# Grouped-query attention in tiles of 4 heads x 32 queries, with two 64-row score products side by side

**Profiler page.** One profiled execution on the slowest core, in us unless ns is written; L12 is line 12 of the kernel. 1 busy time (PEld: TensorE's weight loads), 2 busy tenths in 40 slices (PEclk: granted clock), 3 DMA queues, 4 the chain that ended last, 5 costly groups with the idle time before them and its releaser, 6 DMA issues. The chain is left out here.

```text
span 5564.9 us, 94109 instructions
## 1 busy us (share of the span) xinstructions
PE 4532.7 (81%) x32180; PEld 3220.3 (58%) x32180; DVE 3229.0 (58%) x10586; ACT 3025.2 (54%) x6487; POOL 361.5 (6%) x491
## 2 busy tenths in 40 slices
PE   6877777777777878728199999999799999997998
PEld 4555555555555555627066666666455555566775
DVE  5777777777777777500355555555444444444444
ACT  5777777777777677303055555555355555553222
POOL 0000000000000000041511111111100000000000
PEclk9889999999999898669599999999899999997999
DMA  0000000000000001012100000000000000000001
GB/s 14 10 8 9 9 9 9 9 9 9 9 9 9 9 9 45 1 57 77 44 1 0 0 0 0 0 0 0 3 5 5 4 4 4 4 4 16 0 0 30
DMA packets 115156, 61.76 MB, mean 11 GB/s; under 512 B 50848, under 2 KB 108960, under 8 KB 114976
## 3 DMA queue, kind: packets, MB, share of 16 engines
q1 hardware_dynamic: 108960, 46.23, 3.3%
q0 software_dynamic: 6016, 13.64, 0.8%
HBM read 26.06 MB, written 18.87 MB: 8 GB/s over the span
## 5 line engine op out<-in xcount | busy, mean ns | idle before, releaser
L568 ACT ACTIVATE s_root<-s_dist,ones 128x1024 f32<-128x1024 f32 x720 | 797.8, 1113 | 551.5 <-PE s_dist L490 548.0
L639 DVE BATCH_NORM_STATS2 s_st<-s_w 128x6 f32<-128x512 f32 (+7 forms) x2048 | 791.5, 446 | 344.2 <-ACT s_w L575 341.2
L490 PE MATMUL s_dist<-s_step_hi,ident_h 128*128 128x512 f16 (+7 forms) x2048 | 381.9, 307 | 492.2 <-DVE s_step_hi L655 491.9
L575 ACT ACTIVATE s_w<-s_root 128x512 f32<-128x512 f32 x1152 | 661.8, 621 | 18.3
L1467 ACT ACTIVATE mla_att<-mla_scores,mla_peak 128x128 f32<-128x128 f32 (+1 forms) x1024 | 340.3, 429 | 473.5 <-DVE mla_peak L1539 473.5
L1477 ACT ACTIVATE gqa_attT<-gqa_scores 128x512 f32<-128x512 f32 x384 | 208.4, 594 | 585.8 <-PE gqa_scores L1430 585.8
L490 PEld LDWEIGHTS s_dist<-s_step_hi,ident_h 128*128 128x128 f16 x2048 | 160.2, 104 | 632.5 <-DVE s_step_hi L655 591.3
L1539 DVE TENSOR_REDUCE mla_peak<-mla_scores 128x4 f32<-128x1024 f32 (+1 forms) x192 | 234.8, 1223 | 489.4 <-PE mla_scores L1420 489.4
L1467 ACT ACTIVATE gqa_att<-gqa_scores,gqa_peak 128x128 f32<-128x128 f32 (+1 forms) x1024 | 417.1, 443 | 22.3 <-DVE gqa_peak L1539 22.3
L1762 PE MATMUL mla_scores<-mla_kM,mla_qT 128*128 128x512 f32 x768 | 383.6, 622 | 13.1 <-DMA mla_kM<-mla_kT 13.1
L1539 DVE TENSOR_REDUCE gqa_peak<-gqa_scores 128x4 f32<-128x1024 f32 (+1 forms) x192 | 235.0, 1224 | 255.9 <-PE gqa_scores L1420 255.9
(11 more groups left out here) (241 smaller groups left out, 8213.3 us busy)
## 6 DMA issues: line engine op xcount, KB each, us to landing
s_qM<-s_qT SPq DMA_DIRECT2D x512, 8.0 KB
mla_kM<-mla_kT SPq DMA_DIRECT2D x512, 8.0 KB
slots<-s_slot_zeros SPq DMA_DIRECT2D x8, 640.0 KB, 6.1
s_rows<-slots SPq DMA_DIRECT2D x40, 128.0 KB, 2.2
done<-s_res POOLq DMA_DIRECT2D x40, 128.0 KB, 2.2
s_xin<-in_L_attn_x SPq DMA_DIRECT2D x32, 128.0 KB, 2.3
s_xres<-in_L_attn_x SPq DMA_DIRECT2D x32, 128.0 KB, 2.2
s_w<-in_L_ffn_W SPq DMA_DIRECT2D x16, 256.0 KB, 3.4
```

The costliest lines, as they stand in the source:

```text
L490: last = pe.matmul(interleaved(dist[s], mu)[:, at:at + keys, :], identity[:, :], broadcast_middle(values[:, unit:unit + 2], keys), start=F ...
L568: act.activation(root[s][:, :], dist[s][:, :], ACT.Abs_reciprocal_sqrt, bias=c["ones"][:, 0:1])\
L575: act.activation(w[s][:, part], root[s][:, part], ACT.Square).then_inc(w_ready[s], 1)
L639: last = dve.bn_stats(st[s][:, unit:unit + 2, :].rearrange("p h c -> p (h c)"), w[s][:, at:at + 2 * keys_of(b)])
```

**Timings so far.**

| | before |
|---|---|
| measured time, median of 3 runs | 5568.58 us |
| the profiled execution, its own time | 5566.52 us |
| its span | 5564.9 us |
| TensorE matmul (PE) | 4532.7 us, 81% of the span, 32180 instructions |
| TensorE weight load (PEld) | 3220.3 us, 58% |
| VectorE (DVE) | 3229.0 us, 58% |
| ScalarE (ACT) | 3025.2 us, 54% |
| GpSimd (POOL) | 361.5 us, 6% |
| mean granted clock of TensorE | 0.929 |

**Computes.**

```python
def _L1_attn_ref(x, Wq, Wk, Wv, Wo):
    HQ, HKV, HD = (16, 4, 64)
    G = HQ // HKV
    b, t, _ = x.shape                          # 32, 256, 128
    q = (x @ Wq).reshape(b, t, HKV, G, HD)
    k = (x @ Wk).reshape(b, t, HKV, HD)
    v = (x @ Wv).reshape(b, t, HKV, HD)
    scores = jnp.einsum('bqhgd,bkhd->bhgqk', q, k) / jnp.sqrt(jnp.float32(HD))
    causal = jnp.tril(jnp.ones((t, t), bool))
    attn = jax.nn.softmax(jnp.where(causal, scores, NEG), axis=-1)
    ctx = jnp.einsum('bhgqk,bkhd->bqhgd', attn, v).reshape(b, t, HQ * HD)
    return ctx @ Wo
...
x = _layernorm(x + _L1_attn_ref(x, L1_attn_Wq, L1_attn_Wk, L1_attn_Wv, L1_attn_Wo), axis=-1)
```

**Change tried.** The stage gets a function of its own, `quad_stage`. A score tile is now 4 heads of one key group x 32 queries (128 rows), and the 256 queries are 8 blocks of 32; block b takes (b+1) x 32 keys. Blocks are paired to chunks of 256 key columns, (7), (0, 6), (1, 5), (2, 4), and (3) with 128, so an element has five chunks in place of six. The contraction runs over 64 rows: key groups 0 and 1 have their head dimensions on partitions 0 to 63, groups 2 and 3 on 64 to 127, and their products go to the two row halves of the array and to separate PSUM banks. The keys are not padded with zeros any more and one of two K projections goes. The mask covers the last 32 columns of each unit. The values of a paired block whose keys begin in the middle of 128 rows come from shifted copies of V, made by six DMAs of SBUF to SBUF per element. ScalarE makes 32 exponentials per element as before, of 32 to 256 columns each; TensorE is released to transpose after each bank of a chunk. The first attention and this stage get semaphores that are cleared and freed behind them, with a barrier of all engines. In `softmax_stage`, which is kept for the latent attention, a constant is renamed and nothing else.

```diff
+QUAD_ROWS = [(7,), (0, 6), (1, 5), (2, 4), (3,)]
+STEPS = len(QUAD_ROWS)
+SLOTS2 = 2
+
+
+def quad_width(j):
+    return P if QUAD_ROWS[j] == (3,) else N
+
+
+def quad_columns(j):
+
+    rows = QUAD_ROWS[j]
+    at = 0
+    for r in reversed(range(len(rows))):
+        yield r, rows[r], at, keys_of(rows[r])
+        at += keys_of(rows[r])
...
+def quad_stage(nc, ctx, sems, name, X, kept, centre, scale, second_scale, stats, c, kind):
...
+    scores = [ps(f"scores{s}", [P, 1024]) for s in range(SLOTS2)]
+    heads = [ps(f"heads{s}", [P, 512]) for s in range(SLOTS2)]
+    work = [ps(f"work{s}", [P, 512]) for s in range(WORK)]
...
+    def slot(u, j):
+        return (u * STEPS + j) % SLOTS2
...
+    def column(j, mu, q, at):
+        return mu * 512 + q * quad_width(j) + at
...
+            def spread(n, u, i, first=False, last=False):
+
+                sp.wait_ge(job_read, projected(n))
+                if k["spread"]:
+                    k["spread"](sp, u)
+                for x in range(3):
+                    low_rows = (3 - x) * QB
+                    sp.dma_start(vX[u][0:low_rows, 2 + 2 * x, :, :], vX[u][0:low_rows, 1, :, :])\
+                        .then_inc(v_spread[u], 16)
+                    sp.dma_start(vX[u][low_rows:P, 3 + 2 * x, :, :], vX[u][0:P - low_rows, 0, :, :])\
+                        .then_inc(v_spread[u], 16)
...
+            def weigh(n, u, i, j):
+
+                s = slot(u, j)
+                pe.wait_ge(attT_ready[s], (used(i, u, j) + 1) * 2)
+                if not never(i, u, j):
+                    pe.wait_ge(heads_read[s], used(i, u, j))
+                if j == 0:
+                    pe.wait_ge(v_spread[u], (i + 1) * 16 * 6)
+                terms = []
+                for half in range(quad_width(j) // P):
+                    for r, b, at, keys in quad_columns(j):
+                        if half * P < at + keys and (half + 1) * P > at:
+                            mixed = half and len(QUAD_ROWS[j]) > 1
+                            values = 2 + 2 * (6 - QUAD_ROWS[j][1]) + (1 - r) if mixed else half
+                            terms.append((half, r, values))
+                for x, (half, r, values) in enumerate(terms):
+                    for q in range(2):
+                        for mu in range(2):
+                            at = column(j, mu, q, half * P)
+                            last = k["weigh"](pe, heads[s], r, mu, q, vX[u][:, values, :, :], attT[s][:, at:at + P],
+                                              x == 0)
+                return last
+
+            def score(n, u, i, j):
+                s = slot(u, j)
+                if j == 0:
+                    pe.wait_ge(job_read, projected(n))
+                    if k["spread"]:
+                        pe.wait_ge(k["spread_done"][u], (i + 1) * k["spread_count"])
+                for x, (r, b, at, keys) in enumerate(quad_columns(j)):
+                    for q in range(2):
+                        for mu in range(2):
+                            dims = slice(mu * 64, mu * 64 + 64)
+                            to = column(j, mu, q, at)
+                            pe.matmul(scores[s][:, to:to + keys], k["queries"](u, q, b)[dims, :],
+                                      k["keys"](u, q)[dims, 0:keys], start=(x == 0 and q == 0), stop=False,
+                                      tile_position=(mu * 64, 0), skip_group_check=True)
+                ends = [(at + keys) // QB - 1 for r, b, at, keys in quad_columns(j)]
+                width = quad_width(j)
+                step = ends[-1] - ends[0] or 1
+                for mu in range(2):
+                    out = scores[s][:, mu * 512:mu * 512 + 2 * width].rearrange("p (q e k) -> p q e k", q=2, k=QB)
+                    out = out[:, :, ends[0]:ends[-1] + 1:step, :]
+                    last = pe.matmul(out, c["minus_ident_bf"][:, :],
+                                     far[:, :].unsqueeze(1).unsqueeze(1).to_broadcast([P, 2, len(ends), QB]),
+                                     start=False, stop=True, skip_group_check=True)
+                last.then_inc(scored[s], 1)
+
+            def turn(n, u, i, j):
+                s = slot(u, j)
+                width = quad_width(j)
+                for mu in range(2):
+                    pe.wait_ge(att_ready[s], used(i, u, j) * 2 + mu + 1)
+                    for at in range(mu * 512, mu * 512 + 2 * width, P):
+                        last = pe.transpose(scores[s][:, at:at + P], att[s][:, at:at + P], c["ident"][:, :])
+                    last.then_inc(turned[s], 1)
+
+            def body(n, u, i, first=False, last=False):
+                for j in range(STEPS):
+                    if exists(j, SLOTS2, first):
+                        weigh(*behind(n, u, i, j, SLOTS2))
+                    score(n, u, i, j)
+                    run_step(n, u, i, j, first, last, job, ["take"])
+                    if exists(j, SLOTS2 - 1, first):
+                        turn(*behind(n, u, i, j, SLOTS2 - 1))
+                    run_step(n, u, i, j, first, last, job, ["other"])
+                if last:
+                    for j in range(STEPS, STEPS + SLOTS2):
+                        weigh(n, u, i, j - SLOTS2)
+                        if j < STEPS + SLOTS2 - 1:
+                            turn(n, u, i, j - SLOTS2 + 1)
+                    run_tail(job)
...
+            def exponentials(n, u, i, j):
+                s = slot(u, j)
+                act.wait_ge(peak_ready[s], used(i, u, j) + 1)
+                for mu in range(2):
+                    for q in range(2):
+                        for r, b, at, keys in quad_columns(j):
+                            at = column(j, mu, q, at)
+                            unit = k["unit"](r, mu, q)
+                            last = act.activation(att[s][:, at:at + keys], scores[s][:, at:at + keys], ACT.Exp,
+                                                  bias=peak[s][:, unit:unit + 1], accum_out=total[s][:, unit:unit + 1])
+                    last.then_inc(att_ready[s], 1)
+
+            def copy(n, u, i, j):
+                s = slot(u, j)
+                for mu in range(2):
+                    part = slice(mu * 512, mu * 512 + 2 * quad_width(j))
+                    act.wait_ge(turned[s], used(i, u, j) * 2 + mu + 1)
+                    act.activation(attT[s][:, part], scores[s][:, part], ACT.Copy).then_inc(attT_ready[s], 1)
+
+            def body(n, u, i, first=False, last=False):
+                for j in range(STEPS):
+                    if exists(j, SLOTS2 - 1, first):
+                        copy(*behind(n, u, i, j, SLOTS2 - 1))
+                    exponentials(n, u, i, j)
+                if last:
+                    copy(n, u, i, STEPS - 1)
...
+            def peaks(n, u, i, j):
+                s = slot(u, j)
+                dve.wait_ge(scored[s], used(i, u, j) + 1)
+                width = quad_width(j)
+                for x, (r, b, at, keys) in enumerate(quad_columns(j)):
+                    source = scores[s][:, :].rearrange("p (m x) -> p m x", m=2)[:, :, 0:2 * width]\
+                        .rearrange("p m (q k) -> p m q k", q=2)[:, :, :, at:at + keys]
+                    last = dve.tensor_reduce(k["by_unit"](peak[s], r), source, AX.X, ALU.max, negate=True)
+                last.then_inc(peak_ready[s], 1)
+
+            def sums(n, u, i, j):
+
+                s = slot(u, j)
+                units = 4 * len(QUAD_ROWS[j])
+                dve.wait_ge(att_ready[s], (used(i, u, j) + 1) * 2)
+                dve.reciprocal(rinv[s][:, 0:units], total[s][:, 0:units]).then_inc(rinv_ready[s], 1)
+
+            def body(n, u, i, first=False, last=False):
+                for j in range(STEPS):
+                    if exists(j, SLOTS2 - 1, first):
+                        sums(*behind(n, u, i, j, SLOTS2 - 1))
+                    peaks(n, u, i, j)
+                    if j == 0 and not last:
+                        if not first:
+                            dve.wait_ge(rows_kept, n)
+                        normalise_rows(n + 1, 1 - u)
+                    run_step(n, u, i, j, first, last, job)
+                if last:
+                    sums(n, u, i, STEPS - 1)
+                    run_tail(job)
...
 def gqa(dram):
...
-        kT = [sb(f"kT{u}", [P, HKV, 2, N]) for u in range(2)]
-        v = [sb(f"v{u}", [P, 2, HKV * HD]) for u in range(2)]
-        oT = [sb(f"oT{u}", [P, PAIRS, N]) for u in range(2)]
-
-        rsumsT = [sb(f"rsumsT{b}", [P, 4 * P]) for b in range(2)]
+
+        qT = [sb(f"qT{u}", [P, 2, BLOCKS, 4, QB]) for u in range(2)]
+        kT = [sb(f"kT{u}", [P, 2, N]) for u in range(2)]
+        vX = [sb(f"vX{u}", [P, 8, HKV, HD]) for u in range(2)]
+        oT = [sb(f"oT{u}", [P, GROUPS, N]) for u in range(2)]
+        rsumsT = [sb(f"rsumsT{s}", [P, 4 * P]) for s in range(SLOTS2)]
...
             def dve_part(dve, w, u):
-                for r in range(2):
-                    rows_of = slice(r * HD, (r + 1) * HD)
```

(175 more changed lines are left out.)

205 lines of the change are left out of this document (202 added, 3 removed).

**Estimate beforehand.** TensorE was taken to bound the grouped-query stage; its work falls to about 27 us per element, but with chain waits 31 us was expected against 38.1: 7 x 32 = 225 us less, predicted 5,345 us, range 5,265 to 5,450.

**Outcome.** Faster: a run takes 5.2% less time than it did.

| | before | after |
|---|---|---|
| measured time, median | 5562.3 us (4 runs) | 5270.37 us (4 runs, 5254.96 to 5287.05) |
| ratio | | 0.9483, 95% interval 0.9458 to 0.9508 |
| span of the profiled execution | 5564.9 us | 5285.5 us |
| TensorE busy | 4532.7 us, 81% | 4246.7 us, 80% |
| VectorE / ScalarE busy | 3229.0 / 3025.2 us | 3097.2 / 2936.3 us |

What follows compares the result with a forecast made beforehand.

Steps and rivals of the forecast that it cites:

- Main cause: Grouped-query attention stage: TensorE is the bound, busy 385.43 of 400 us; its work falls by 9 to 10 us per element.
- Scores: Score products on TensorE: 11.9 us per element falls to about 4.5, nearer 5.5 with narrow products; saving taken as 5.5.
- Mask: Mask products on TensorE: 2.7 us per element, shrinking to 32 columns per unit, 2.0 us less.
- K projection and transposes: TensorE per element: one K projection of four passes goes, 1.0 us, and twelve of 48 transposes, about 1.3 us.
- Weighing the values: Weighing on TensorE: same columns in twice as many instructions, roughly even.
- the light steps wait on the chain: Steps without step 2's projections wait for peak reduction (1.2 us), exponentials and copies (3.3 us), handovers: about 5 us per step.
- The way to a slower time: Gaps pull down the granted clock; half the stage at half speed: about 40 us per element, 5,630 us; slower 0.05.

**Why the prediction was right in direction and too cautious in size.**

The forecast was 5,345 us, from 5,265 to 5,450; measured were 5270.37 us, at the lower end. It had 31 us per batch element of the grouped-query stage where 29.4 came out.

- **Main cause, as predicted.** TensorE sets this stage (busy 96.4% of a steady stretch of 400 us before, 94.6% after, clock 1.00), and the score products take 5.45 us of it per element in place of 10.94: 5.49 of the 8.66 us saved. Two things make this up. There are a quarter fewer score columns, worth 2.7 us if the time goes by columns (an estimate: 10.94 x 4,608 / 6,144 = 8.2; no run had the fewer columns in passes over all 128 rows). And the products of the two 64-row halves of the array run side by side, the other 2.8 us by this estimate. Without the second nearly all is lost: with the halves' products kept apart by the mask between them, scores and mask took 11.8 us per element, against 12.7 before the change and 5.96 after it; an element took 35.3 in place of 29.4 us, and the kernel 5490.78 us, 0.9804 of the kernel before in place of 0.9483. With no mask between them, but all products of one half before those of the other, an element took 31.7 us (5375.08 us, ratio 0.961). TensorE work added as products of zeros came back in full: 1.95 us per element, with 1.9 to be expected from its columns (5360.97 us, ratio 0.9599).
- **Scores: the number right, in part by luck.** The prediction took them as 11.9 us before, from the busy time of their rows; from start to start they were 10.94. For after it said 4.5 us, nearer 5.5 with the narrow products; its own price of 0.135 us per pass gives 36 x 0.135 = 4.9 and not 4.5. It chose a saving of 5.5 us where 11.9 and 5.5 would have given 6.4, and the two errors cancelled.
- **Mask: mis-sized.** It was to save 2.0 us and saved 1.23. The 2.7 us taken for it was the busy time of its matmul rows, which contains the overlap with their neighbours; from start to start it had cost 1.74 us.
- **K projection and transposes: right.** Forecast 1.0 and 1.3 us, measured 0.87 and 1.3. Weighing the values, twice as many passes for the same columns, is even (6.1 to 6.0 us). TensorE's busy time is 27.9 us per element, with 27 forecast; most of the difference is the mask.
- **The step that failed: "the light steps wait on the chain", about 5 us each.** It added the peak reduction (1.2 us), ScalarE's 3.3 us and the handovers into one length per step, and so put 4 us on top of TensorE's work. The three light steps take 5.02, 4.48 and 4.08 us from score to score, and TensorE idles 1.54 us per element (1.32 before). None of that is for exponentials or ScalarE's copies: 0.92 us is for the next element's normalised rows, which VectorE makes behind a peak reduction, and 0.61 us for its copy of the transposed sums. The reduction of one chunk runs while TensorE transposes and ScalarE copies the chunk before it; it doesn't add to ScalarE's time. With an unused copy of the scores on ScalarE, 1.1 us, put between peaks and exponentials of every full chunk, an element took only 0.7 us more; holding the transposes back until all exponentials of a chunk were made cost 0.2 us. So this term was 2.5 us too long, TensorE's work 0.9 us too short, and together they make 1.6 us x 32 = 51 us of the 75 us between forecast and median. The rest is within the spread of the changed kernel's runs, 32 us.
- **VectorE has little room.** With each peak reduction made twice the kernel took 5502.56 us (ratio 0.9866), 213 us more by the length of its elements. Hardly an exponential was late then, but VectorE's normalised rows and its copies of the sums, which stand behind the reductions in its order.
- **The way to a slower time did not occur.** It was to be gaps that pull the granted clock down to half. The clock stayed at 1.00 throughout the stage's steady part. With the reductions doubled it did fall: TensorE idled 4.6 us per element, the clock went to 0.50 for a part of each, a mean of 0.91, and this cost 3.5 us per element. The fall that was looked at came right after a wait of 2.05 us; the longest wait in the steady part of the changed kernel is 0.9 us.

**What to carry to other kernels.**

Products over 64 rows are worth laying on different row halves of the array, alternating in program order, with nothing that uses all rows in between: four f32 products of 256 columns then took 1.07 us, against 1.83 us for four over all rows in the kernel before and 2.25 us with a mask between the halves. Here each half wrote to PSUM banks of its own; one bank for both was not tried. When a bound engine keeps its order and its work shrinks, count a chain on other engines against it only where its parts really follow each other; draw two neighbouring steps before adding their lengths. And look at the engine that serves the bound one in small copies: 5.1 us more of VectorE's work per element cost 6.7 us, 4.5 us more of ScalarE's 0.7 us.

**What the runs showed of the hardware that was not expected.**

TensorE does not start its passes strictly in program order when they lie in different row halves. In the run with half 0's products first, a 224-column pass that is ninth in order started at 3049.694 us, before the sixth to eighth pass (32 columns, from 3049.717 us on), which belong to the other half. All 96 chunks of two blocks in that run show this. With four passes of one half followed by four of the other, they started in pairs (13 ns apart) and the chunk took 1.07 us, as if they alternated; with eight and eight, overlap began only at the fifth. The Trainium skill ("TensorE: Matmul & The Clock Gate", "The mechanism") says that matmuls start and end in program order, while weight loads may be pulled ahead; in this trace the starts differ from that, and the measurement decides. How many instructions ahead TensorE takes such a pass from was not tried beyond these two patterns.

The first pass of a group of score passes is followed late: 0.320 us lie between the first two starts of 256 columns and 0.216 us between the later ones, in the kernel before as in the changed one, and also behind a mask over all rows. Going over from 64-row passes to the mask takes 0.309 us from start to start, where the 128-row passes before took 0.216. In the run with the mask between the halves each half alone took as long as both take in pairs (1.06 and 1.07 us for 256 columns, 1.32 and 1.32 us for 224 and 32), which is 5.4 us per element; the mask took the other 0.5 us of the 5.9.
